# Attention and quantised linear layer in one kernel: the attention tile's product moved ahead of the shift split, and four small products moved to other steps

### What does this kernel compute?

```python
xn = _layernorm(x, axis=-1)
x = x + _L0_attn_ref(xn, w_q, w_k, w_v, w_o) + _L0_ffn_ref(xn, weight, bias, delta_w, delta_act)

# _L0_attn_ref, scale = HEAD_DIM ** (-0.5)
q, k, v = (x @ w_q.T, x @ w_k.T, x @ w_v.T)   # each reshaped to (B, S, NUM_HEADS, HEAD_DIM)
scores = jnp.einsum('bqhd,bkhd->bhqk', q, k) * scale
weights = jax.nn.softmax(scores, axis=-1)
out = jnp.einsum('bhqk,bkhd->bqhd', weights, v)
return out.reshape(B, S, D_MODEL) @ w_o.T

# _L0_ffn_ref
x_q = mxfp4_pseudo_quant(x, delta_act)
w_q = mxfp4_pseudo_quant(weight, delta_w.reshape(-1, 1))
return jnp.einsum('bsd,od->bso', x_q, w_q) + bias
```

### What was edited?

`QUANT` and `OUT` are the (step, block) places of the small products; the ring, the TensorE order and the ScalarE order are all made from them. The second quantised piece goes from step 7 to step 6, the output pieces from steps 12 and 14 to 9 and 13; the transposition of the shift stays at step 11. On GpSimd `split_shift(g + 1)` goes behind the three instructions that make the attention tile.

```diff
-QUANT, OUT = ((4, 1), (7, 1)), ((12, 1), (14, 1))
+QUANT, OUT = ((4, 1), (6, 1)), ((9, 1), (13, 1))
...
                 pool.tensor_tensor(y_tail[:, g] if f < 0 else f_sum[:], f_sum[:], f_quant[:, 1], ALU.add).then_inc(s_fb, 1)
-                if g < NG - 1:
-                    split_shift(g + 1)
                 if f >= 0:
                     pool.wait_ge(s_al, 3 * 16 * (f + 1))
                     if f:
                         pool.wait_ge(s_xo, KK * f)
                     pool.tensor_tensor(a_tile[:], a_raw[:], a_inv[:], ALU.mult).then_inc(s_an, 1)
                     pool.wait_ge(s_an, 3 * f + 1)
                     pool.tensor_copy(a_split[:, 0], a_tile[:]).then_inc(s_an, 1)
                     pool.wait_ge(s_an, 3 * f + 2)
                     pool.tensor_tensor(a_split[:, 1], a_tile[:], a_split[:, 0], ALU.subtract).then_inc(s_an, 1)
+                if g < NG - 1:
+                    split_shift(g + 1)
```

### Where does the old version spend its time?

The page is one execution under the profiler, slowest core; times in us unless marked ns, Lnnn a source line. Parts: engine busy times, 40 slices in busy tenths (PEclk is TensorE's granted clock), DMA queues, the critical chain, the costliest instruction groups (busy, mean ns, idle before and its releaser), DMA issues.

```text
span 2627.4 us, 65063 instructions
## 1 busy us (share of the span) xinstructions
PE 2570.1 (98%) x26352; PEld 706.6 (27%) x26352; DVE 2450.7 (93%) x2399; ACT 2458.1 (94%) x4734; POOL 1015.1 (39%) x1736
## 2 busy tenths in 40 slices
PE   7999999999999999999999999999999999999998
PEld 4552222222222222222222222222222222222223
DVE  6779999999999999999999999999999999999971
ACT  5558999999999999999999999999999999999995
POOL 3113333233323443344334433443344334434451
PEclk9999999999999999999999999999999999999999
DMA  4641101110111111111111111111111111111101
GB/s 143 174 129 34 28 27 35 33 34 22 33 33 44 34 40 44 46 35 39 44 46 34 38 46 46 33 39 46 45 34 38 50 52 42 48 50 53 40 24 49
DMA packets 127235, 125.02 MB, mean 48 GB/s; under 512 B 42748, under 2 KB 109820, under 8 KB 126456
## 3 DMA queue, kind: packets, MB, share of 16 engines
q1 hardware_dynamic: 126936, 120.86, 16.3%
HBM read 85.66 MB, written 34.46 MB: 46 GB/s over the span
## 4 chain that ended last, share of the span: by engine, by line
PE 90%; ACT 8%; DVE 1%; issue 1%; DMA 0%; POOL 0%; SPq 0%; POOLq 0%; DVEq 0%; ACTq 0%
PE ps_o L955 41%; PE ps_s L992 37%; ACT probs L776 6%; PE ps_s L839 3%; PE ps_s L980 2%; PE ps_s L972 2%; ACT o_raw L765 1%; PE ps_m L857 1%; PE ps_m L875 1%; PE ps_s L965 1%; PE ps_m L1046 0%; PE ps_s L846 0%; PE ps_s L891 0%; PE ps_m L814 0%; PE ps_o L814 0%
## 5 line engine op out<-in xcount | busy, mean ns | idle before, releaser
L1236 DVE TENSOR_REDUCE maxes<-ps_m 128x1 f32<-128x1024 f32 x2048 | 2349.3, 1217 | 76.3 <-PE ps_m L875 65.0
L776 ACT ACTIVATE probs<-ps_s 128x512 f32<-128x512 f32 x4096 | 2218.1, 596 | 44.7 <-PE ps_s L992 16.8
L955 PE MATMUL ps_o<-probs,vall 128*17 128x256 f32 x16384 | 1272.5, 385 | 0.0
L992 PE MATMUL ps_s<-qop,kop 50*128 50x512 f16 x4096 | 1246.6, 382 | 18.4 <-ACT probs L776 13.4
L875 PE MATMUL ps_m<-kop,qop 48*128 48x512 f16 x4096 | 1247.4, 382 | 8.0 <-DVE maxes L1236 4.4
L992 PEld LDWEIGHTS ps_s<-qop,kop 50*128 50x128 f16 x4096 | 253.5, 94 | 917.6 <-ACT probs L776 720.0
L955 PEld LDWEIGHTS ps_o<-probs,vall 128*17 128x17 f32 x16384 | 280.2, 95 | 716.8 <-issue 412.9
L613 POOL TENSOR_TENSOR f_sum<-f_sum,f_quant 128x256 f32<-128x256 f32 x64 | 46.8, 731 | 757.9 <-ACT f_quant L788 757.9
L875 PEld LDWEIGHTS ps_m<-kop,qop 48*128 48x128 f16 x4096 | 250.8, 94 | 42.6 <-DVE maxes L1236 30.1
L616 POOL TENSOR_TENSOR f_sum<-f_sum,f_quant 128x256 f32<-128x256 f32 x48 | 35.1, 731 | 295.7 <-ACT f_quant L788 295.7
L839 PE MATMUL ps_s<-a_tail,w_split 128*128 128x512 f16 x384 | 96.5, 389 | 3.7 <-DVE a_tail L1162 2.3
(11 more groups left out here) (152 smaller groups left out, 1294.7 us busy)
## 6 DMA issues: line engine op xcount, KB each, us to landing
qop<-parts SPq DMA_DIRECT2D x384, 64.0 KB, 2.3
kop<-parts SPq DMA_DIRECT2D x384, 64.0 KB, 2.4
parts<-split SPq DMA_DIRECT2D x64, 256.0 KB, 2.2
probs<-x SPq DMA_DIRECT2D x16, 512.0 KB, 4.1
f_x<-x SPq DMA_DIRECT2D x64, 128.0 KB, 2.1
attn<-o_raw SPq DMA_DIRECT2D x252, 32.0 KB, 1.7
a_raw<-attn SPq DMA_DIRECT2D x48, 128.0 KB
a_inv<-inverses SPq DMA_DIRECT2D x96, 64.0 KB
```

The source lines that it names most:

```text
L776: act.activation(probs[:, (KB * g + t) % PROBS, j], score_bank(g, t, j), ACT.Exp, scale=SCALE).then_inc(s_pr, 1)
L955: mm = pe.matmul(ps_o[32 * j:32 * j + VE, cols], value_rows(g, t), probs[:, (KB * g + t) % PROBS, j, cols], start=(t == 0 and half == 0), ...
L992: pe.matmul(score_bank(g, t, j), kop[0:KS, u, t * P:(t + 1) * P], qop[0:KS, u, j * QC:(j + 1) * QC], start=True, stop=True).then_inc(s_sc, 1)
L1236: dve.tensor_reduce(maxes[:, par, tile, p:p + 1], ps_m[:, bank], AX.XY, ALU.max).then_inc(s_mx, 1)
```

### How fast was the old version?

| What | Number |
|---|---|
| time, median of 3 (range) | 2627.64 us (2627.29 to 2628.96) |
| profiled execution: time, span | 2629.2 us, 2627.4 us |
| granted clock of TensorE, mean | 0.996 |
| busy share of PE, DVE, ACT, POOL | 98%, 93%, 94%, 39% |
| the chain that ended last | PE 90%, ACT 8%, DVE 1%, issue 1% |
| DMA, mean over the span | 48 GB/s |

### What happened to the run time?

New time over old: 1.0378, so slower.

The changed kernel takes 2726.79 us (median of 6 runs, 2719.09 to 2732.52), the kernel before 2627.47 us (2625.6 to 2629.08). The ratio is 1.0378, with a 95% interval of 1.0367 to 1.0388: slower by about 99 us. The prediction had 2656 us and a range that ends at 2676 us. The profiled execution is the shortest of the six, 89.9 us longer in its span than before; the other five had a mean granted clock of 0.982 to 0.984, against 0.986 in it.

A forecast was written before the change was run, and what follows sets the result against it. TensorE was taken to set the pace in the heads, with 90% of the chain. From 2627.47 us before, new TensorE waits of 45 x 0.63 = 28 us, other moves free, gave 2656 us, range 2632 to 2676 us.

The forecast's parts named there:

- moving a small product costs nothing by itself: Within a head on TensorE: quantised piece stays about 0.33 us, output piece 0.44 us; only waits appearing or going matter.
- the tile's loads end GpSimd's wait: On GpSimd before the attention tile's product: sum done near 1715.2, then a wait for loads ending near 1719.0 and 1756.0.
- The wait per head: TensorE before the first output piece at step 9: 0.63 us on average in 45 heads, 28 us more.
- two heads: Neighbouring heads in the earlier trace: parts ready at 1720.94 and 1757.94, TensorE there at 1720.02 and 1757.60; waits 0.92, 0.34 us.
- The sum: Last transfers' end plus GpSimd's 1.94 us gives when the tile's parts are ready, set against TensorE's arrival.
- neither the shift split nor the quantising would cost anything: On GpSimd: shift split ends near 1722.7, before its turn at about 1724.4; quantising is done earlier; no cost.
- The way to a faster kernel: Most heads' loads land a microsecond earlier, no wait, TensorE's 0.22 us behind the shift regained: near 2620 us; faster, chance 0.07.

### Why was the prediction right in direction and wrong in size?

**The main cause.** The first output piece was put at step 9, where TensorE arrives before GpSimd has the two parts of the attention tile. In 46 of the 48 heads with output pieces it stood there, for 64.1 us in all. In 17 of them its clock then fell to the lower level for a while, which cost 25.5 us; in all, TensorE was busy for 29.4 us more with the same work. Waits and busy time together, 93.5 us, account for the 90 us between the profiled spans. With the output pieces alone put back to steps 12 and 14 the kernel took 2626.28 us, as before the change; with the first piece at step 10 it took 2630.93 us.

**That moving a small product costs nothing by itself** held within 0.14%. The medians of the two runs just named differ from that of the kernel before by 0.14% at most, with the second quantised piece at step 6 and the new order on GpSimd kept in both.

**That the tile's loads end GpSimd's wait** was right. GpSimd waits for them in all 48 heads, 194.7 us in all. With these loads ahead of twelve operand loads in SyncE's order the kernel took 2674.78 us, and with the operand loads also held until the tile had landed 2646.62 us, while TensorE's waits before the output products went from 64.1 to 38.0 and 16.4 us.

**The wait per head was mis-sized: 0.63 us in each of 45 heads predicted, 28 us in all; 1.41 us in each of these 45 measured, 63.4 us in all.** The three last heads, which have no operand loads ahead of the tile's and were left out, stood for 0.7 us together. The prediction read its 0.63 us from two heads of the trace before. In these same two heads TensorE now stood for 1.59 and 1.18 us, in place of 0.92 and 0.34:

```profile
1769.92 0.49 PE L980 MATMUL ps_s<-wo_split,a_split 128*128 128x256 f16 x3 [1.59 <-POOL a_split L625]
1808.73 0.49 PE L980 MATMUL ps_s<-wo_split,a_split 128*128 128x256 f16 x3 [1.18 <-POOL a_split L625]
```

The sum was short in three places. The first and largest: the two parts of the tile were taken to be ready 1.94 us after the last quarter microsecond with traffic, which is 3.9 and 3.6 us after the issue of the first `a_inv` (the `a_inv` are the last of the tile's loads). SyncE's timeline before has these issues:

```profile
1715.11 1.23 SPq L484 DMA_DIRECT2D a_inv<-inverses  x2
1752.41 1.23 SPq L484 DMA_DIRECT2D a_inv<-inverses  x2
```

But in the changed kernel GpSimd began the product only 4.24 and 4.13 us after the issue (1767.84 - 1763.60 and 1806.64 - 1802.51), which makes the sum short by 0.35 and 0.54 us. The windows of the changed kernel, for a head in which the product starts at 1728.61:

```profile
1727.50:1728.00 0.50, 0.50 (x8) 0.08 (x4) 0.50 (x1) 0.49 (x2) 0.00 (x0) 1.00 0.16 24
1728.00:1728.50 0.50, 0.50 (x10) 0.13 (x8) 0.50 (x2) 0.50 (x2) 0.00 (x0) 1.00 0.02 5
```

Traffic fades just after 1728, and GpSimd starts up to 0.6 us later. The Trainium skill, in "DMA: Bandwidth & Descriptors", section "Anatomy of one DMA — SWDGE (gpsimd) path", says of transfers issued on GpSimd's path that the semaphore can't be raised before the last byte is confirmed as landed. These loads are issued by SyncE; the trace agrees as to the order, with the fraction of a microsecond that it shows. The second: from the end of the second part (1730.55) to TensorE's output product (1730.70) it is 0.15 us, which the sum left out. The third: `a_inv` was issued 0.15 to 0.18 us later against TensorE's arrival than in the trace of before. These three make up the difference in both heads.

Beside this, the two heads were too small a sample. They lie in the middle one of three batches, and there the loads land sooner. From the issue of `a_inv` to the product, the changed kernel takes 5.00 us in heads 16 to 31, 4.12 us in heads 32 to 47 and 5.20 us in heads 48 to 63, and TensorE's waits are 1.70, 0.94 and 1.37 us on average. That the two heads, at 1.39 us on average, measured about the mean of all 48 (1.34 us) was chance: they stood longer than most of their batch. The difference between the batches was in the trace of before. Its SyncE timeline issues `a_inv` from 1226.33 in a head of the first batch, and its windows view shows traffic until 1231.25, 4.9 us later, where in the first head that was looked at it was 1719.00 - 1715.11 = 3.9 us. The timeline:

```profile
1226.33 1.24 SPq L484 DMA_DIRECT2D a_inv<-inverses  x2
```

and the windows:

```profile
1230.75:1231.00 0.25, 0.25 (x8) 0.00 (x1) 0.25 (x2) 0.25 (x2) 0.00 (x0) 1.00 0.50 102
1231.00:1231.25 0.25, 0.25 (x8) 0.11 (x4) 0.25 (x1) 0.25 (x1) 0.00 (x0) 1.00 0.07 18
1231.25:1231.50 0.25, 0.25 (x4) 0.00 (x0) 0.25 (x1) 0.24 (x2) 0.00 (x0) 1.00 0.00 0
```

Why the middle batch lands sooner wasn't tried.

**The clock was left out altogether.** The prediction took a wait as costing its own length. In 17 heads it cost about 1.5 us more: four steps between the two output products took 10.90 to 10.96 us in place of 9.43, 25.5 us in all. After a stand of 1.81 us the granted clock was 0.50 for some 3.5 us. The Trainium skill, in "TensorE: Matmul & The Clock Gate", section "Loop structure matters more than you think", says that a long wait for a DMA between matmuls lets TensorE drop to its lower clock. The trace agrees as to the direction; the stands after which it dropped here were only 1.63 to 2.65 us long.

**That neither the shift split nor the quantising would cost anything** was right: with the output pieces at their old places and both still behind the tile on GpSimd, the kernel took 2626.28 us, so no time was lost.

**The way to a faster kernel** (loads that land a microsecond earlier, and 0.22 us regained behind the shift) did not come about: GpSimd waited for the loads in every head, and the two score blocks behind the shift stand 0.43 us apart after as before.

### What carries over to other kernels?

Before an instruction of the engine that sets the pace is moved ahead, work out the arrival of its operands in several parts of the run, not in two neighbouring repetitions: here one third of the heads got its loads 0.9 to 1.1 us sooner after their issue than the rest, and the sample lay in that third. Count from the instruction that uses the data, not from the last traffic, and add the hand-over. A wait on TensorE can cost more than its length, as the clock can fall behind it; placing the product one step later, 2.19 us, was enough here to be rid of nearly all of both.

### What did the runs show of the hardware that was not expected?

- The clock can fall after waits of less than 2 us, and waits of one length came out both ways: of two waits of 1.63 us in the changed kernel one was followed by the lower clock (10.90 us between the output products) and one was not (9.43 us). With waits of 4.2 us in front of the first output product, when the shift split was put back ahead of the tile on GpSimd, the clock fell in every one of 46 heads, and the loss was about 2.5 us a head.
- In that same run the clock stayed at its lower level for some 96 us near the end (2864 to 2960), although TensorE was busy all along behind the wait that came first. Why is open.
- Loads issued behind a transfer can delay it: from the issue of `a_inv` to its use it took 5.85 us in place of 5.00 in the first batch when twelve operand loads were issued directly after it, and 5.01 us again with these held back.
